# Products without use ahead of two waits of TensorE in shared steps 1 to 14 of a decoder layer

### What does this kernel compute?

```python
def _silu_and_mul(gate_up):
    d = gate_up.shape[-1] // 2
    g, u = (gate_up[..., :d], gate_up[..., d:])
    return jax.nn.silu(g) * u
...
shared_out = _silu_and_mul(xf @ shared_w1.T) @ shared_w2.T      # inner width 704, done here as 2 x 352
logits = xf @ gate_w.T
probs = jax.nn.softmax(logits.astype(jnp.float32), axis=-1)
routing_weights, selected = jax.lax.top_k(probs, TOP_K)
...
x = x + _L0_attn_ref(_layernorm(x, axis=-1), ...)
x = x + _L0_xattn_ref(16, 128, 512, L0_xattn_w, L0_xattn_u, _layernorm(x, axis=-1), ctx_2048)
x = x + _L0_ffn_ref(_layernorm(x, axis=-1), ...)
```

### Which lines change?

In steps 1 to 14 TensorE issues three products of the identity into the bank of the transposes before it waits for `hid` (from step 2 on), and two into the bank of the down product before it waits for `hT_hi` and `hT_lo`. The wait for the bank in question (`hT_lo` of the step before; `added`) stands ahead of the products.

```diff
+KEPT_WARM = 14
...
-                def idle_products(count):
+                def idle_products(count, to=bank[1]):
                     for _ in range(count):
-                        pe.matmul(bank[1][:, 0:P], ident[:, :], ident[:, :], start=True, stop=True)
+                        pe.matmul(to[:, 0:P], ident[:, :], ident[:, :], start=True, stop=True)
...
                     if t > 1:
+                        wait(pe, hT_lo, t - 1)
+                        if t <= KEPT_WARM:
+                            idle_products(3, HT_)
                         pe.wait_ge(hid_done, t)
-                        wait(pe, hT_lo, t - 1)
                         hidden_transposes(pe, HT_)
...
                     if back:
+                        if t <= KEPT_WARM:
+                            if t == 1:
+                                pe.wait_ge(acc_done, NSTEP_B)
+                            wait(pe, added, t - 2)
+                            idle_products(2, YS[1 - par])
                         pe.wait_ge(hT_hi, t)
                         pe.wait_ge(hT_lo, t)
```

### What did one profiled run look like?

One profiled execution on the slowest core, in us unless ns is written; L12 is line 12 of the kernel. 1 busy time (PEld: TensorE's weight loads), 2 busy tenths in 40 slices (PEclk: granted clock), 3 DMA queues, 4 the chain that ended last, 5 costly groups with the idle time before them and its releaser, 6 DMA issues. The chain is left out here.

```text
span 1923.9 us, 39584 instructions
## 1 busy us (share of the span) xinstructions
PE 1881.1 (98%) x11198; PEld 1697.5 (88%) x11199; DVE 1021.3 (53%) x2205; ACT 858.3 (45%) x1880; POOL 1022.0 (53%) x1092
## 2 busy tenths in 40 slices
PE   9999999999999999999979999999999999999998
PEld 8888888888888888888868998889899999999997
DVE  5744444444566666666567465444454455444454
ACT  5654545444566675766656212223233333333332
POOL 5544444442454455544575115886633424588887
PEclk9999999999999999999989999999999999999999
DMA  8877878878677777778353338777644545699999
GB/s 271 263 243 243 274 263 268 274 262 307 234 255 242 263 253 258 272 237 283 111 190 114 116 106 288 238 247 220 200 130 132 135 129 143 163 223 222 198 222 270
DMA packets 235234, 421.46 MB, mean 219 GB/s; under 512 B 40944, under 2 KB 97776, under 8 KB 235120
## 3 DMA queue, kind: packets, MB, share of 16 engines
q1 hardware_dynamic: 118736, 309.74, 49.7%
q10 hardware_dynamic: 95904, 59.15, 11.1%
q0 software_dynamic: 20480, 51.13, 10.6%
HBM read 275.08 MB, written 144.83 MB: 218 GB/s over the span
## 5 line engine op out<-in xcount | busy, mean ns | idle before, releaser
L1235 PE MATMUL bank<-w_hi,xT 128*128 x1776 | 475.3, 330 | 3.8 <-DVE xT L1882 3.8
L1085 PE MATMUL bank<-w_hi,xT 128*128 128x512 f32 x1000 | 345.4, 406 | 0.0
L1235 PEld LDWEIGHTS bank<-w_hi,xT 128*128 128x128 f32 x1776 | 317.4, 189 | 12.2 <-issue 7.3
L1511 POOL TENSOR_TENSOR rr<-rr,expo 128x4 f32<-128x4 f32 x128 | 128.9, 1007 | 329.3 <-DVE rr L1771 328.9
L1235 PE MATMUL bank<-w_lo,xT 128*128 x888 | 287.3, 324 | 0.0
L1245 PE MATMUL bank<-w_hi,hT 128*128 x666 | 229.9, 399 | 9.3 <-DVE hT L649 9.3
L1085 PEld LDWEIGHTS bank<-w_hi,xT 128*128 128x128 f32 x1000 | 188.0, 188 | 39.4
L1882 DVE TENSOR_TENSOR xT<-bank,xT 128x512 fp32r<-128x512 f32 x111 | 76.7, 691 | 274.4 <-ACT xT L1427 254.7
L1111 PE MATMUL bank<-w_hi,xT 128*128 128x256 f32 x1000 | 203.2, 288 | 0.0
L1085 PE MATMUL bank<-w_lo,xT 128*128 128x512 f32 x500 | 197.6, 395 | 0.0
L1142 PE MATMUL bank<-w_hi,oT 128*128 128x512 f32 x512 | 192.7, 417 | 0.0
(11 more groups left out here) (267 smaller groups left out, 4105.9 us busy)
## 6 DMA issues: line engine op xcount, KB each, us to landing
xT<-xT_att SPq DMA_DIRECT2D x124, 512.0 KB, 3.9
w_hi<-w_split SPq DMA_DIRECT2D x64, 512.0 KB, 5.0
w_lo<-w_split SPq DMA_DIRECT2D x64, 512.0 KB, 6.3
rows_flat<-blank SPq DMA_DIRECT2D x111, 264.0 KB, 4.3
raw<-in_weights SPq DMA_DIRECT2D x82, 276.0 KB, 3.6
w_split<-w_hi SPq DMA_DIRECT2D x64, 276.0 KB, 3.7
w_split<-w_lo SPq DMA_DIRECT2D x64, 276.0 KB, 4.3
xT<-xT_ffn SPq DMA_DIRECT2D x32, 512.0 KB, 3.4
```

The lines of the kernel that those rows point to most:

```text
L1085: last = pe.matmul(bank[par][:, :], tile_of(s)[:, a, c * P:(c + 1) * P], w_hl[w][:, fw, c * 512:(c + 1) * 512], start=n == 0, stop=n == 11)
L1235: last = pe.matmul(out_[:, 0:I], xT[:, par, a, c * P:(c + 1) * P], flat(w_hl[w])[:, bass.ds(at + (c * CW + half_ * (I + E)), I)], start=n ...
L1511: pool.tensor_tensor(rr[:, :], rr[:, :], expo[:, :], ALU.pow).then_inc(pw_done, 1)
```

### How fast was the old version?

| what | value |
|---|---|
| time, median of 3 (lowest, highest) | 1925.41 us (1919.05, 1925.55) |
| the profiled execution: time, span | 1925.66 us, 1923.9 us |
| mean granted clock of TensorE in it | 0.991 |
| TensorE busy | 1881.1 us, 98% |
| VectorE, ScalarE, GpSimd busy | 1021.3, 858.3, 1022.0 us |
| transposes of `hid` in steps 2 and 13 (start of the first) | 982.05 us, 1070.98 us |

### Faster or slower?

Change in run time: +0.3%.

| | before | after |
|---|---|---|
| median of 20 runs (lowest, highest) | 1923.62 us (1919.05, 1927.5) | 1929.25 us (1925.24, 1934.62) |
| span of the profiled execution | 1923.9 us | 1932.9 us |
| transposes of `hid`, step 0 to step 15, in it | 118.23 us | 124.01 us |
| mean granted clock of TensorE | 0.991 | 0.992 |

The ratio is 1.003 with a 95% interval of 1.0022 to 1.0038: the change costs 0.3%, some 5.6 us.

A forecast was written before the change was run, and what follows sets the result against it. TensorE was taken to bound the kernel where the change acts. From 1925.4 us, 15.5 us of products were added, 7 us hidden and 2 us of clock gain subtracted: about 1932 us, range 1923 to 1940 us.

The forecast's parts named there:

- from step 7 on TensorE is busy all of the time: Shared steps from step 7: TensorE always busy at the full clock; long standstills and a lower clock only in the first steps.
- half of the waits are longer than the products put into them: Waits ahead of the down product (7.1 us) and transposes (2.0 us): half outlast their two or three products.
- The price of a product: TensorE, steps 1 to 14: one product of two records costs 0.23 us, 67 products 15.5 us.
- steps without a wait pay for all five products: About half of the steps have no wait at all and pay 1.15 us each.
- What is hidden: Steps 1 to 14: some 4 us hidden step by step in waits, 3 us more by delay; 7 us subtracted.
- pushing back what follows: The three products delay what follows in their step, eating into the later wait for the transposed values: 3 us.
- the clock: Two 10 us stretches at 0.83, costing at most 1.7 us each: about 2 us back there and shortly behind.
- The rival of the forecast: VectorE and ScalarE's recurrence holds the shared steps; products fall into waits, full clock returns 5 us: near 1920 us; no separate chance.

The follow-up runs named there:

- e2v: Not a run but a name of the code: the recurrence's product on GpSimd, for which TensorE waits (line 175); no time of a kernel belongs to it.

### Why was the prediction right?

The measured outcome is 0.3% slower, 1929.25 us against 1923.62 us (ratio 1.003, interval 1.0022 to 1.0038). The main cause: the 67 products take 14.9 us of TensorE, the engine that bounds these steps, and only 9.1 us of that are hidden, nearly all in time in which it would have stood. The 5.8 us that remain show as the growth of a distance in the trace, that from the transposes of `hid` in step 0 to those in step 15, 118.23 to 124.01 us, and are carried unchanged to step 31. Products in steps 7 to 14 alone, where TensorE already worked at the full clock, make 4.47 us of it; those in steps 1 to 6 alone make 1.28 us. Twenty of them kept only in the nine places where TensorE waited cost nothing (1922.7 us against 1922.4).

The forecast also said that from step 7 on TensorE is busy all of the time. That is misread: it was busy for 9.06 and 7.61 us in two stretches of 10 us there (from 1036 and from 1056 us), with waits of 0.94, 0.96 and 1.43 us in steps 9, 11 and 12. The working did count these waits. That half of the waits are longer than the products put into them is short as well: eight of the nine are.

The price of a product, forecast at 0.23 us and 15.5 us in all, measured 0.22 us and 14.9 us.

That steps without a wait pay for all five products, forecast at 1.15 us each, held: 1.12 us more in step 8. With the products only at places without a wait the kernel took 1927.96 us against 1922.4.

What is hidden was forecast at 7 us (4 in the waits themselves and 3 by pushing back what follows) and measured 9.1 us; this term was too small. The waits of TensorE between the two ends of the distance sum to 15.4 us before and 7.4 us after. Of these 8.0 us, 5.7 went ahead of the down product and 0.6 ahead of the transposes of `hid`; 0.7 went at a transpose of the recurrence and 1.0 at a gate product that had waited for a transfer, two places that the forecast did not count, as it left out a wait of 0.56 us ahead of the down product of step 2. That products push back what follows them held, but its reach is short. Products that stood only at places without a wait still had 5.1 of their 10.5 us hidden: they make TensorE late for a wait that comes soon behind them, and that wait shrinks. A part of it is something that the forecast had not thought of: VectorE was put back against GpSimd, its scan in step 9 ran beside a GpSimd product for 0.27 us in place of 1.86, and it took 2.43 us in place of 4.02, so that the values were there sooner after the transposes. That this is the cause of the shorter scan is read from the traces and was not tried by itself. A delay from steps 1 to 6 was not eaten by the waits of steps 9, 11 and 12, which stayed at 0.97, 0.91 and 1.46 us, because the engines waited for had been moved back with TensorE (VectorE's scan in step 9 by the same 1.25 us). The other 1.1 us of the 9.1 probably lie in how the waits are read (this was not tried by itself): a record of the product ahead of a wait lasts 0.32 us, while the next one of its kind starts 0.16 us after it, so an idle time that is counted from the modelled end is some 0.16 us shorter than the time in which another product could have been issued. Seven waits are gone as a whole, and seven times 0.16 is 1.1 us. In steps 9 and 11 the time changed by -0.06 us each with five products, so that 1.18 us were hidden, behind waits that the trace puts at 0.94 and 0.96 us.

The step that failed is the clock: about 2 us were forecast to come back, and none did with the change. The mean clock was 0.83 in both of the first two stretches (966 to 986 us) before and after, and one minus the clock over the first 50 us sums to 5.1 us in both. The longest standstills of these two stretches, at transposes of the recurrence, got no products and were 1.89 and 3.63 us before, 1.89 and 2.96 us after. Two reasons were shown. Two or three products are too few for the long waits: two in front of the down product of step 4 left 1.92 us of standing, and the clock fell as before; with twice the products in every step (four there, and TensorE 1.5 us later at the transposes ahead of it) the wait was gone, the clock stayed at 1.00, and the next down product and gate product took 4.20 us in place of 5.74. And where the clock was held up at another place it bought nothing: with the three waits of steps 0 and 1 filled by 26 products the clock went from 0.83 to 1.00 from 966 to 986 us, the gate product of step 2 from 3.8 to about 2.1 us, and TensorE then stood 1.55 us for ScalarE in its place. The distance was 118.27 us against 118.23.

The Trainium skill, page TensorE: Matmul & The Clock Gate, section HAM oscillation — how this bites in real kernels, prices time at the lower clock at half of itself, as the extra wall time. In step 4 the trace agrees roughly: 5.74 against 4.20 us for work that ran partly at the lower clock. In step 2 it doesn't hold as wall time: the 1.7 us that the gate product saved became a wait, and there the measurement decides.

The missing clock gain and the larger hiding had opposite signs: in place of 7 + 2 = 9 us, 9.1 us were saved from 14.9 us. That these two misses cancel is luck. The rest of the distance between the forecast 1932 us and 1929.25 us is the kernel before itself, whose median was 1925.41 us in three runs and 1923.62 us in twenty (1.8 us), and the price of the products (0.6 us). The rival of the forecast, a pace set by the recurrence with a full clock and an end near 1920 us, falls with the second half of the steps: with products in steps 7 to 14 alone the distance grew by 4.47 us at the full clock, and with twice the products in all steps by 15.06 us.

### What carries over to other kernels?

Products that only keep TensorE busy are free in a wait; elsewhere they cost up to their full issue time (in these steps 47 of them cost half of it, 5.4 of 10.5 us). Place them by the waits of the trace, step for step, rather than in every step of a range, and do not hope that a later wait will pay for an earlier delay if the engine waited for follows TensorE itself.
A lower clock is worth repairing only where no other engine ends the next wait: look at what the stretch behind it waits for before counting the gain. How much of a standstill has to be filled differed here: two products in a wait of 2.3 us left the clock as it was, and with 15 in the wait of 3.6 us, of which 1.5 us stayed, it was full. If a wait ends with VectorE, look at what GpSimd does beside it: that may be the cause to work on.

### What did the runs show of the hardware that was not expected?

VectorE's instructions of the recurrence grew by the time that they ran beside GpSimd's products of 128x1024 elements. The scan in step 9 took 4.02 to 4.05 us in the four traces in which it met GpSimd's `e2v` for 1.86 to 1.89 us (the kernel before, and those with products only in waits, in the three earlier waits, or in steps 1 to 6). It took 2.43 or 2.44 us in the three in which they met for 0.27 to 0.29 us, and 2.30 us with twice the products, where they did not meet. An equal scan ahead of the transposes of step 4 took 3.31 to 3.35 us in all eight traces and met GpSimd's `dE` for 1.14 to 1.19 us each time. Length less meeting is 2.15 to 2.17 us in all fifteen scans that met one. GpSimd's `w_lo`, which this second scan met for 0.67 to 2.24 us as well, made no difference. `nmean`, on 128x2 elements, took 2.22 us beside `e2v` and 0.17 us without it. No run moved GpSimd's work by itself, so the cause rests on this regularity.

The expert blocks have two paces, with the same instructions. In the kernel before, the transposes of `hid` of three blocks in a row start 6.26 us apart:

```profile
1512.89 0.49 PE L639 MATMUL bank<-ident,hid 128*128 128x128 f32 x3
1519.15 0.49 PE L639 MATMUL bank<-ident,hid 128*128 128x128 f32 x3
1525.41 0.49 PE L639 MATMUL bank<-ident,hid 128*128 128x128 f32 x3
```

and after the change, in the same blocks, 6.32 to 6.33 us:

```profile
1518.17 0.49 PE L640 MATMUL bank<-ident,hid 128*128 128x128 f32 x3
1524.49 0.49 PE L640 MATMUL bank<-ident,hid 128*128 128x128 f32 x3
1530.82 0.49 PE L640 MATMUL bank<-ident,hid 128*128 128x128 f32 x3
```

From step 31 to the last block it took 718.7 us before and 722.9 us after. Over the six experiments the same stretch took 713.8 to 723.7 us, without relation to the number of products (719.7 us with 134 of them, 723.7 us with 26, 713.8 us with 40). Of the some 110 distances between blocks 74 were 6.26 us before and 17 after; in the other kernels 14 to 76 were. That scatter of 10 us is larger than the change's effect. The profiled spans differ by 9.0 us where the medians differ by 5.6: 5.9 us up to step 31, 4.2 us in the blocks, and 1.0 us less behind them. What sets the pace of an execution there was not tried and stays open.
